# A graph layer on one core: hand-ordered first tiles, the weight on the scalar engine's queue, statistics seven steps ahead, and the first adjacency chunk prepared in pieces

### Which function is being tuned?

```python
def layer(x, adj, weight, bias):
    m, v = mean(x, -1), var(x, -1)
    h = maximum((x - m) / sqrt(v + 1e-5), 0)          # layer norm, then relu
    a = adj.astype(float32)
    deg = sum(a, axis=1, keepdims=True)
    x1 = a @ h / deg
    return x + concatenate([x1, h], axis=1) @ weight + bias
```

### What was edited?

The three loads of the weight move from SyncE's queue to ScalarE's. Statistics run seven tiles ahead, in a hand-written list for the first tiles, and are finished per tile; the groups are 1, 1 and 2 tiles and then 4. `norm_scale` has five instructions in place of six, and the addition of EPS to the variance becomes the bias of ScalarE's square root. `relu`, `high_part` and `low_part` work one tile less ahead, `right_sums`, `high_forms` and `low_forms` one tile less behind. On VectorE `low_forms` goes before `norm_scale` in a step. The first two tiles' statistics and the weight's scale are ordered by hand ahead of the steps; half of the weight's high part moves from ScalarE to GpSimd. The first adjacency chunk is cut into its five instructions, one in each of steps 26 to 30 (`blocks` holds its two transposes, `left_sum` its three sums); the second goes behind the steps. The cut diff:

```diff
-    STATS, RELU, HIGH, LOW, TRANS, EVAC, SUMS, TOP, REST = 9, 4, 3, 3, 1, -1, -2, -3, -4
-    STEPS = range(-STATS, NQ - REST)
-    GROUPS = [(0, 1), (1, 2)] + [(b, b + 2) for b in range(2, NB, 2)]
-    NORM_AT = {2 * b1 - STATS: g for g, (b0, b1) in enumerate(GROUPS)}
-    LOAD_AT = {8: 0, 27: 1}
-    FILL_AT = {29: 0, 33: 1}
+    STATS, RELU, HIGH, TRANS, EVAC, TOP, REST = 7, 3, 2, 1, -1, -2, -3
+    STEPS = range(-RELU, NQ - REST)
+    GROUPS = [(0, 1), (1, 2), (2, 4)] + [(j, j + 4) for j in range(4, NQ, 4)]
+    NORM_AT = {-2: 2, 1: 3, **{j0 - 4: g for g, (j0, j1) in enumerate(GROUPS) if j0 >= 8}}
+    STATS_AT = {-2: (2, 3, 4), -1: (5, 6), 0: (7,), 1: (8,), 2: (9, 10), 3: (11,), **{j - STATS - 1: (j,) for j in range(12, NQ)}}
+    LOAD_AT = {8: 0, 26: 1}
+    FILL_AT = 26
...
 # SyncE: the loads of the weight between load_x(0) and load_x(1) go
...
 # GpSimd
+            pool.wait_ge(wscale_ready, 1)
+            pool.tensor_scalar(wparts[:, 0, 1], wsb[:, 1].rearrange("p s f -> p (s f)"), wscale[:, 0:1], None, ALU.mult)\
+                .then_inc(w_high, 1)
...
-                if 0 <= s + LOW < NQ:
-                    low_part(s + LOW)
-                if 0 <= s + SUMS < NQ:
-                    right_sums(s + SUMS)
+                if 0 <= s + HIGH < NQ:
+                    low_part(s + HIGH)
+                if 0 <= s + EVAC < NQ:
+                    right_sums(s + EVAC)
...
 # ScalarE
-                act.wait_ge(stats_v, g + 1)
-                nc.scalar.activation(std[:, b], var[:, b], ACT.Sqrt).then_inc(std_ready, 1)
+                act.wait_ge(consts, 1)
+                act.wait_ge(stats_done, GROUPS[g][1])
+                nc.scalar.activation(std[:, j], mv[:, j, :, 1], ACT.Sqrt, bias=eps[:, 0:1]).then_inc(std_ready, 1)
...
+            act.dma_start(wsb[:, :, 0, 0:H], w_v[0, :, :, H:FO]).then_inc(w_in, 16)
+            act.dma_start(wsb[:, :, 0, H:FO], w_v[0, :, :, 0:H]).then_inc(w_in, 16)
+            act.dma_start(wsb[:, :, 1, :], w_v[1]).then_inc(w_in, 16)
+
+            for g in range(2):
+                sqrt_var(g)
             for s in STEPS:
-                if s in NORM_AT:
-                    sqrt_var(NORM_AT[s])
                 if 0 <= s + TRANS < NQ:
                     copy_hT(s + TRANS)
-                if 0 <= s + RELU < NQ:
-                    relu(s + RELU)
-                if s == -RELU:
-                    act.wait_ge(wscale_ready, 1)
-                    nc.scalar.activation(wparts[:, 0], wsb.rearrange("p c s f -> p c (s f)"), ACT.Copy,
-                                         scale=wscale[:, 0:1]).then_inc(w_high, 1)
+                if s in NORM_AT and s >= 0:
+                    sqrt_var(NORM_AT[s])
                 if 0 <= s + TOP < NQ:
                     high_forms(s + TOP)
                 if 0 <= s + EVAC < NQ:
                     take_g(s + EVAC)
+                if 0 <= s + RELU < NQ:
+                    relu(s + RELU)
+                if s + RELU == 1:
+                    high_weight()
+                if s in NORM_AT and s < 0:
+                    sqrt_var(NORM_AT[s])
...
 # VectorE: norm_scale
-                step(nc.vector.reciprocal(r0[:, b], std[:, b]))
-                step(nc.vector.tensor_tensor(r1[:, b], r0[:, b], r0[:, b], ALU.mult))
-                step(nc.vector.tensor_tensor(r1[:, b], r1[:, b], var[:, b], ALU.mult))
-                step(nc.vector.tensor_scalar(r1[:, b], r1[:, b], -0.5 * SCALE, 1.5 * SCALE, ALU.mult, ALU.add))
-                step(nc.vector.tensor_tensor(rs[:, b], r1[:, b], r0[:, b], ALU.mult))
+                step(nc.vector.reciprocal(rs[:, j], std[:, j]))
+                step(nc.vector.scalar_tensor_tensor(out=r1[:, j], in0=var, scalar=EPS, in1=rs[:, j],
+                                                    op0=ALU.add, op1=ALU.mult))
+                step(nc.vector.scalar_tensor_tensor(out=r1[:, j], in0=r1[:, j], scalar=-0.5 * SCALE, in1=rs[:, j],
+                                                    op0=ALU.mult, op1=ALU.mult))
+                step(nc.vector.scalar_tensor_tensor(out=rs[:, j], in0=r1[:, j], scalar=1.5 * SCALE, in1=rs[:, j],
+                                                    op0=ALU.add, op1=ALU.mult))
...
 # VectorE: the order
+            norm_stats(0)
+            norm_stats(1)
+            norm_scale(0)
+            largest_weight()
+            norm_scale(1)
+            scale_factors()
             for s in STEPS:
-                if s == 2 - STATS:
-                    largest_weight()
-                if s == 3 - STATS:
-                    scale_factors()
                 if 0 <= s + EVAC < NQ:
                     make_z(s + EVAC)
                 if 0 <= s + HIGH < NQ:
                     high_part(s + HIGH)
-                    if s + HIGH == 0:
-                        split_weight()
-                if s in NORM_AT:
-                    norm_scale(NORM_AT[s])
+                if s + HIGH == 1:
+                    split_weight()
                 if 0 <= s + REST < NQ:
                     low_forms(s + REST)
-                if 0 <= s + STATS < NQ:
-                    norm_stats(s + STATS)
-                if s in FILL_AT:
-                    dve.wait_ge(w_ready if FILL_AT[s] == 0 else gz_done, 1 if FILL_AT[s] == 0 else NQ)
-                    chunk(0, FILL_AT[s], 0)
+                if s in NORM_AT and s >= 0:
+                    norm_scale(NORM_AT[s])
+                for j in STATS_AT.get(s, ()):
+                    norm_stats(j)
+                if s in NORM_AT and s < 0:
+                    norm_scale(NORM_AT[s])
+                if FILL_AT <= s < FILL_AT + 2:
+                    blocks(0, 0, 0, s - FILL_AT)
+                if FILL_AT + 2 <= s < FILL_AT + 5:
+                    left_sum(0, 0, s - FILL_AT - 2)
...
-            dve.wait_ge(form_ready, NQ)
-            pair(0, 0, 2)
+            dve.wait_ge(gz_done, NQ)
+            pair(0, 0, 1)
```

More of the change, by code:

```diff
@@ L36, in graph_layer_kernel @@
     GB = 3
-    STATS, RELU, HIGH, LOW, TRANS, EVAC, SUMS, TOP, REST = 9, 4, 3, 3, 1, -1, -2, -3, -4
-    STEPS = range(-STATS, NQ - REST)
-    GROUPS = [(0, 1), (1, 2)] + [(b, b + 2) for b in range(2, NB, 2)]
-    NORM_AT = {2 * b1 - STATS: g for g, (b0, b1) in enumerate(GROUPS)}
-    GROUP_OF = [g for g, (b0, b1) in enumerate(GROUPS) for b in range(b0, b1)]
-    LOAD_AT = {8: 0, 27: 1}
-    FILL_AT = {29: 0, 33: 1}
+    STATS, RELU, HIGH, TRANS, EVAC, TOP, REST = 7, 3, 2, 1, -1, -2, -3
+    STEPS = range(-RELU, NQ - REST)
+    GROUPS = [(0, 1), (1, 2), (2, 4)] + [(j, j + 4) for j in range(4, NQ, 4)]
+    GROUP_OF = [g for g, (j0, j1) in enumerate(GROUPS) for j in range(j0, j1)]
+    NORM_AT = {-2: 2, 1: 3, **{j0 - 4: g for g, (j0, j1) in enumerate(GROUPS) if j0 >= 8}}
+    STATS_AT = {-2: (2, 3, 4), -1: (5, 6), 0: (7,), 1: (8,), 2: (9, 10), 3: (11,), **{j - STATS - 1: (j,) for j in range(12, NQ)}}
+    LOAD_AT = {8: 0, 26: 1}
+    FILL_AT = 26
     assert Q == 4 and F == 256 and FO == 256 and F * SCALE ** 2 < 65504 ** 2 and NB == 16 and NP == 32
@@ L76, in graph_layer_kernel @@
         biasb = sb("biasb", [P, FO], fp32)
-        ident = sb("ident", [P, P], fp16)
         wmax = sb("wmax", [P, 1], fp32)
         wtop = sb("wtop", [P, 1], fp32)
+        eps = sb("eps", [P, 1], fp32)
         wpow = sb("wpow", [P, 1], fp32)
@@ L96, in graph_layer_kernel @@
         hf = h_ring[:, 0:2 * HB * F].rearrange("p (n u f) -> p n u f", n=HB, u=2)
-        hT = h_ring[:, 6 * F:10 * F].bitcast(fp16).rearrange("p (n e c a k) -> p n e c a k", n=2, e=2, c=FC, a=2)
+        hT = h_ring[:, 6 * F:10 * F].bitcast(fp16).rearrange("p (n u c a k) -> p n u c a k", n=2, a=2, u=2, c=FC)
         wparts = h_ring[:, 10 * F:14 * F].bitcast(fp16).rearrange("p (a c f) -> p a c f", a=2, c=FC)
         gt = work[:, 0:8 * GB * H].rearrange("p (n s f) -> p n s f", n=GB, s=8)
-        small = work[:, 8 * GB * H:28 * H].rearrange("p (n b i) -> p n b i", n=8, b=NB)
-        var, std, r0, r1, rs, nb = [small[:, n] for n in range(6)]
+        small = work[:, 8 * GB * H:8 * GB * H + 8 * NQ].rearrange("p (n j u) -> p n j u", n=4, j=NQ)
+        std, r1, rs, nb = [small[:, n] for n in range(4)]
+        ident = work[:, 8 * GB * H + 8 * NQ:8 * GB * H + 8 * NQ + P // 2].bitcast(fp16)
         hp = forms[:, :, :, :].rearrange("p t s f -> p t (s f)")[:, :, HP:HP + 4 * F]\
@@ L108, in graph_layer_kernel @@
         res = work[:, 3207:3207 + 2 * FO].rearrange("p (m f) -> p m f", m=2)
-        mv = sb("mv", [P, NB, XB, 2], fp32)
+        mv = sb("mv", [P, NQ, 2, 2], fp32)
         acc_a = ps("acc_a", [P, 2, 512], fp32)
@@ L130, in graph_layer_kernel @@
         vstep = sem("vstep")
-        stats_v = sem("stats_v")
+        stats_done = sem("stats_done")
         std_ready = sem("std_ready")
@@ L139, in graph_layer_kernel @@
         relu_done = sem("relu_done")
+        hT_done = sem("hT_done")
         high_done = sem("high_done")
         h_ready = sem("h_ready")
-        hT_done = sem("hT_done")
         hT_ready = sem("hT_ready")
@@ L216, in send @@
```

(117 more changed lines are left out.)

### Where does the old version spend its time?

One profiled execution on the slowest core, in us unless ns is written; L12 is line 12 of the kernel. 1 busy time (PEld: TensorE's weight loads), 2 busy tenths in 40 slices (PEclk: granted clock), 3 DMA queues, 4 the chain that ended last, 5 costly groups with the idle time before them and its releaser, 6 DMA issues.

```text
span 945.8 us, 20508 instructions
## 1 busy us (share of the span) xinstructions
PE 893.1 (94%) x7810; PEld 753.6 (80%) x7810; DVE 836.8 (88%) x1071; ACT 185.3 (20%) x331; POOL 500.3 (53%) x612
## 2 busy tenths in 40 slices
PE   1978788999999999999999999999999999999996
PEld 1434346888888888888888888888888888888885
DVE  7899979998898899898888898889888888989994
ACT  3878772000000000000000000000000000000000
POOL 2688996445544544445555545555554555554430
PEclk9999999999999999999999999999999999999999
DMA  6375358999999999999999999999999999999921
GB/s 206 90 176 162 87 113 185 211 220 204 196 191 181 194 200 192 192 197 190 185 200 191 193 192 192 189 180 199 196 197 195 196 195 185 199 193 194 189 56 33
DMA packets 93140, 168.71 MB, mean 178 GB/s; under 512 B 10304, under 2 KB 11200, under 8 KB 93120
## 3 DMA queue, kind: packets, MB, share of 16 engines
q0 software_dynamic: 69632, 134.23, 78.2%
q1 hardware_dynamic: 23488, 34.23, 12.5%
HBM read 285.87 MB, written 16.78 MB: 320 GB/s over the span
## 4 chain that ended last, share of the span: by engine, by line
PE 94%; issue 3%; DVE 2%; DMA 0%; SPq 0%; ACT 0%; DVEq 0%; ACTq 0%
PE acc_a L582 47%; PE acc_b L582 24%; PE acc_c L582 12%; PE acc_b L572 5%; PE acc_a L572 5%; PE p_t L559 1%; DVE stats L402 0%; DMA ring<-in_L_gnn_weight_dram 0%; SPq L199 0%; DVE forms L437 0%; DVE ring L463 0%; DVE wmax L442 0%; DVE mv L406 0%; DVE work L182 0%; ACT ring L341 0%
## 5 line engine op out<-in xcount | busy, mean ns | idle before, releaser
L582 PE MATMUL acc_a<-forms,ring 128*128 128x256 f16 x4096 | 490.2, 273 | 2.8 <-ACT work L347 2.8
L582 PEld LDWEIGHTS acc_a<-forms,ring 128*128 128x128 f16 x4096 | 400.3, 98 | 52.3 <-ACT work L347 3.3
L274 POOL DMA_DIRECT2D stage<-in_adj_dram x256 | 148.4, 582 | 242.1 <-DVE ring L479 218.5
L582 PE MATMUL acc_b<-forms,ring 128*128 128x257 f16 (+1 forms) x2048 | 266.5, 273 | 0.0
L582 PEld LDWEIGHTS acc_b<-forms,ring 128*128 128x128 f16 x2048 | 200.1, 98 | 24.4
L479 DVE STREAM_TRANSPOSE ring<-stage 128x1024 uint32<-128x1024 uint32 x128 | 156.1, 1220 | 41.0 <-PE acc_c L582 40.9
L373 ACT ACTIVATE work<-acc_a 128x512 f32<-128x512 f32 x64 | 38.3, 598 | 674.9 <-PE acc_a L582 674.9
L484 DVE TENSOR_TENSOR ring<-ring 128x2048 f16<-128x2048 f16 x128 | 159.7, 1248 | 4.4
L476 DVE STREAM_TRANSPOSE ring<-stage 128x1024 uint32<-128x1024 uint32 x128 | 158.4, 1238 | 0.1
L582 PE MATMUL acc_c<-forms,ring 128*128 128x257 f16 x1024 | 133.9, 273 | 0.0
L487 DVE TENSOR_TENSOR ring<-ring 128x1024 f16<-128x1024 f16 x128 | 113.3, 885 | 4.4
(11 more groups left out here) (62 smaller groups left out, 493.1 us busy)
## 6 DMA issues: line engine op xcount, KB each, us to landing
stage<-in_adj_dram POOLq DMA_DIRECT2D x256, 512.0 KB, 8.9
stage<-in_x_dram SPq DMA_DIRECT2D x64, 128.0 KB, 3.0
out_dram<-stage SPq DMA_DIRECT2D x64, 128.0 KB, 2.1
work<-out_dram SPq DMA_DIRECT2D x128, 64.0 KB, 2.3
out_dram<-work SPq DMA_DIRECT2D x128, 64.0 KB, 1.7
ring<-in_L_gnn_weight_dram SPq DMA_DIRECT2D x2, 128.0 KB, 2.4
ring<-in_L_gnn_weight_dram SPq DMA_DIRECT2D x1, 256.0 KB, 3.9
biasb<-in_L_gnn_bias_dram SPq DMA_DIRECT2D x1, 128.0 KB, 3.5
```

The costliest lines, as they stand in the source:

```text
L274: pool.dma_start(stage[K * q:K * q + K, slot], adj_v[p, y, q]).then_inc(staged[slot], 16)
L582: last = nc.tensor.matmul(acc[to], ring_e[:, b, left, w, :, e], forms[:, 2 * (8 * y + w0 + w) + e, right, 0:width], start=(fresh and c == ...
```

### What were the times without the change?

| what | value |
|---|---|
| time, median of 3 (lowest to highest) | 947.11 us (946.74 to 947.62) |
| the profiled execution, its own time | 947.52 us |
| its span in the trace | 945.8 us |
| PE (TensorE) busy | 893.1 us, 94% |
| DVE (VectorE) busy | 836.8 us, 88% |
| ACT (ScalarE) busy | 185.3 us, 20% |
| POOL (GpSimd) busy | 500.3 us, 53% |
| chain that ended last, by engine | PE 94%, issue 3%, DVE 2% |

### What did the forecast say?

VectorE was taken as the limit in the first part, the other engines not far below; the second part would only shift. Gains of 4, 4 and 2 us made 10 us, so 937.1 us, range 931.5 to 942.5.

### Faster or slower?

New time over old: 1.0078, so slower.

The changed kernel takes 954.62 us (954.12 to 955.37), the kernel before in the same runs 947.37 us (946.74 to 947.77). The ratio is 1.0078, 95% interval 1.006 to 1.0095: the changed kernel is slower by 7 us.

What follows compares the result with a forecast made beforehand.

Steps and rivals of the forecast that it cites:

- the three terms: Gains forecast in the first part: 4 us at its start, 4 in its middle, 2 at its end.
- The danger in front: Shorter distances between relu, high_part, low_part, transposes make TensorE wait 0.5 us in 32 steps: about 953 us; slower 0.04.
- The start: Before the first weight product: it starts at about 18.5 us instead of 22.44, a gain of 4 us.
- The middle: Middle of the first part: groups lose an addition and a multiplication, take_g waits less for low_forms; 4 us gained.
- The end: End of the first part: whole chunk held TensorE 2.40 us between two tiles; pieces remove most, 2 us gained.

### Why was the prediction wrong?

The prediction was 937.1 us, a gain of 4 us at the start, 4 in the middle and 2 at the end of the first part. Measured were 954.62 us, 7 slower than before.

**Main cause: a ring in ScalarE's order.** The change moved `high_forms` one tile nearer, to just ahead of the next tile's `take_g`. The three stages of the ring are `take_g` on ScalarE (0.59 us), `right_sums` on GpSimd (2.2 and 2.5 us in the last two rounds) and `high_forms` on ScalarE (0.95 us), and each waits for the one before. At the end of the first part they ran one after the other, 3.75 and 4.06 us a tile, and the second part started 7.77 us after the last weight product's start in place of 5.57. With nothing but `take_g` exchanged with `high_forms` in the changed kernel, the time was 946.17 us, 0.18% under the kernel before; with only the distances of `right_sums`, `high_forms` and `low_forms` shortened in the kernel before, it was 957.04 us, 9.3 slower. Both directions name the same cause. With the exchange the second part started 7.71 us earlier: 0.42 of them lie ahead of the first weight product, where the exchange changes nothing and executions differ by as much, 0.80 in tiles 0 to 24, 0.69 in tiles 24 to 28, 2.85 in tiles 28 to 31, and 2.95 between the last weight product and the second part. So the ring does most of its harm in the last tiles. Even without it only 1.6 of the 10 us of gain are there (946.17 against 947.77 us in the same runs), so the three terms failed too.

**The step that failed.** The prediction gave the shorter distances behind the product no price at all, and looked for a danger only in front, at `relu`, `high_part`, `low_part` and the transposes. Behind the product no step was left between `right_sums` and `high_forms` and the next `take_g`, and the prediction did not follow that way round: ScalarE's wait for the sums ahead of `high_forms` grew from 15.0 to 19.7 us, and all of the 7 us of loss went with the one exchange.

It also credited the wrong part of the change. `take_g` had waited for `low_forms` (7.7 us on one of the two buffers, none after), and the prediction laid the end of that wait to the new order, `low_forms` ahead of `norm_scale`. With only the distances of `right_sums`, `high_forms` and `low_forms` shortened in the kernel before, and `low_forms` still behind `norm_scale`, the wait was gone as well; with only the distances of `high_forms` and `low_forms` put back in the changed kernel, and `low_forms` ahead of `norm_scale`, it was 7.6 us between 25 and 145 us, against 8.9 before. So it was the shorter distance that ended this wait, and the same shortening made the ring.

**The danger in front, held unlikely.** The prediction's other outcome, TensorE waiting for `low_part` in every step because `relu`, `high_part` and `low_part` work one tile less ahead, did come. The kernel after, waits between 25 and 145 us:

```profile
PE p_t L590 <- POOL forms L260: 23.9, 27, 2.6
```

The kernel before has no such wait there. But it is not what made the loss: with these distances put back alone the kernel took 959.11 us; with those of `high_forms` and `low_forms` put back, putting these back as well was worth about 1.6 us (948.25 to 946.63). That the prediction's figure for this outcome, 953 us, came close to the measured time is luck.

**The start, 4 us predicted, 0.16 measured.** Moving the weight to another queue did not bring it beside the x loads for nothing: the first x tile was there at 7.22 us in place of 4.63. With the loads put back on the first queue the first weight product started at 19.87 us in place of 22.28, and the kernel took 953.05 us. The Trainium skill, "DMA: Bandwidth & Descriptors", section "Issuing engines are not separate DMA queues", says that transfers started by different engines run on the same 16 DMA engines and interleave; these 2.6 us agree. The load of the activation table, 1.28 us, had also run at 0.87 us, hidden behind the loads; now it stood at 8.34 us, between the first statistics and the first square root. What kept the start from the predicted 18.5 us beyond the loads was not tried by itself.

**The middle, 4 us predicted, 1.3 lost.** The instructions of the groups' `norm_scale` did become fewer, and VectorE was busy for 22.42 instead of 24.34 us of the window from 75 to 100 us. Yet even with the ring cut by the exchange, tiles 0 to 24 took 96.01 us against 95.49 before, and TensorE's transposes waited 22 us for `low_part`, a wait that was not in the list before. With the distances of `high_forms` and `low_forms` put back and the lead in front longer again, these tiles took 93.11 us, against 95.90 with the short lead: 2.4 of the 4 us were there, and the shorter lead had taken them back. What a longer lead in front together with the exchange would bring was not tried.

**The end, 2 us predicted, from a standstill that was misread.** The prediction laid TensorE's 2.40 us ahead of tile 30's product to the whole adjacency chunk on VectorE. The timelines of the kernel before say otherwise (L274 issues the adjacency loads, L269 is the last sum of `right_sums`, L353 `high_forms`, L347 `take_g`, L572 the weight product):

```profile
133.82 2.30 POOL L274 DMA_DIRECT2D stage<-in_adj_dram  x4
...
139.02 0.45 POOL L269 TENSOR_TENSOR work<-work 128x128 f32<-128x128 f32 x1
...
139.51 0.95 ACT L353 ACTIVATE forms<-work 128x896 f16<-128x896 f32 x1 [3.25 <-POOL work L269]
140.37 0.58 ACT L347 ACTIVATE work<-acc_a 128x512 f32<-128x512 f32 x1
...
141.04 2.75 PE L572 MATMUL acc_a<-ring 128*128 128x512 f16 x12 [2.40 <-issue]
```

Tile 30's product needs the buffer that `take_g` of tile 28 empties (L347, 140.37 us). That stood behind `high_forms`, which waited 3.25 us for the sums, and the sums came late on GpSimd behind the issue of the adjacency loads (2.30 us) and `low_part`. The chunk, 136.70 to 142.5 us on VectorE, shows in the next standstill, of 1.50 us ahead of tile 31. From the weight product of tile 27 to that of tile 31 the kernel before took 17.09 us, the changed one 19.02, with the exchange 15.72, and with the back distances put back 17.08. What cutting the chunk into pieces is worth by itself no run shows.

### What carries over to other kernels?

Before a stage of a pipeline over several engines is moved nearer, write down for each engine which instruction stands ahead of which in its list, and follow every way that leads back to the same engine: the time round it, divided by the tiles that it spans, is a floor for each tile. Moving `high_forms` by one tile changed two tiles a round to one, and no engine's busy share shows that; the chain of waits does, as the same few lines in turn. Ask of each shortened distance which wait it ends and which it makes: here one shortening ended `take_g`'s wait for `low_forms` and closed the ring. And before a load is moved to another queue, look which other load it will delay: here the first x tile came 2.6 us later.

### What did the runs show of the hardware?

VectorE and GpSimd hold each other up on small work. The timeline of the kernel after (L448 is `low_forms`, L428 and L430 are steps of `norm_scale`, L270 is a sum of `right_sums`, L260 is `low_part`):

```profile
119.50 1.35 DVE L448 TENSOR_TENSOR forms<-work,forms 128x896 f16<-128x896 f32 x1
119.97 1.19 POOL L270 TENSOR_TENSOR work<-work 128x128 f32<-128x128 f32 x1
...
121.12 1.15 POOL L260 TENSOR_TENSOR forms<-ring,forms 128x512 f16<-128x512 f32 x1
...
121.21 1.08 DVE L428 SCALAR_TENSOR_TENSOR work<-work 128x8 f32<-128x8 f32 x1
122.33 0.17 DVE L430 SCALAR_TENSOR_TENSOR work<-work 128x8 f32<-128x8 f32 x1
```

An instruction on 128x8 elements takes 1.08 us beside `low_part`, and one of the same kind and size 0.17 us right after it; a sum on GpSimd takes 1.19 us beside `low_forms`, and 0.45 us at its shortest. L428 ends with `low_part`, at 122.29 and 122.27 us; the sum ends 0.31 us after `low_forms`, at 121.16 and 120.85 us. The Trainium skill, "SBUF — State Buffer", section "SBUF: two separate sides", says that a VectorE instruction with two inputs in SBUF and a GpSimd instruction lock a shared pair of ports for a whole instruction and that the later one blocks; these rows, where L428 and L448 read two such inputs, agree.
